# First attention batch begun inside the first expert stage, the code register load moved, and VectorE's order in batch 0 changed

### What does this kernel compute?

```python
def _L0_ffn_ref(x, router_W, router_b, W1, b1, W2, b2):
    probs = softmax(x @ router_W + router_b)
    gates = one_hot(argmax(probs)) * probs
    h = relu(x @ W1[e] + b1[e])            # for each expert e, 128 -> 512
    y = h @ W2[e] + b2[e]                  # 512 -> 128
    return sum_e(gates[e] * y)

def _linear_attention(x, wq, wk, wv, wo):  # 16 heads of 8
    q, k, v = x @ wq, x @ wk, x @ wv
    phi_q, phi_k = elu(q) + 1.0, elu(k) + 1.0
    kv, z = einsum('bshd,bshe->bhde', phi_k, v), sum(phi_k, axis=1)
    num = einsum('bshd,bhde->bshe', phi_q, kv)
    den = einsum('bshd,bhd->bsh', phi_q, z)[..., None] + 1e-06
    return (num / den) @ wo

def _L0_attn_ref(x, ...):
    x = x + _linear_attention(_layernorm(x, ln1_g, ln1_b), wq, wk, wv, wo)
    return x + _lookup_act(_layernorm(x, ln2_g, ln2_b) @ w1) @ w2

x = x + 0.5 * _L0_ffn_ref(_layernorm(x), ...)
x = x + _L0_attn_ref(_layernorm(x), ...)
x = x + 0.5 * _L0_ffn_ref(_layernorm(x), ...)
```

### What was edited?

Batch 0 is normalised by ScalarE and VectorE and turned by TensorE at tile 21 of the first expert stage instead of behind it. GpSimd brings batch 0 back ahead of the last three gathers and splits batch 1's, and its memset of xn moves behind batch 3's. VectorE takes batch 1 back at tiles 21 and 22 instead of 20 and 21. In the attention stage VectorE makes the query features of batch 0 and masks its key-value sums before it combines batch 2 and takes its statistics. In the second expert layer SyncE issues the weights of tiles 0 to 4 (SURE is 5) ahead of the register load of the codes, where it was tiles 0 to 2. The functions norm1, normal1 and turn1 keep their bodies and are defined earlier; the diff leaves that out.

```diff
@@ -24,7 +24,8 @@
 NV = NG * NE
 TPE = TOK // P
 UPTO = [(S * (g + 1) + NE * (P - 1)) // P for g in range(NG)]
-BACK = {16: (0, 1), 17: (2, 3), 20: (4, 5), 21: (6, 7)}
+BACK = {16: (0, 1), 17: (2, 3), 21: (4, 5), 22: (6, 7)}
+TURN_AT = NT - 2
 
 
 PARTS = 2
@@ -381,19 +382,19 @@
             sp.wait_ge(list_ready, 1)
             experts = load_list(sp, lists[0:1, 0, :], NE - 1)
             sp.wait_ge(b2_halved, 1)
-            for k in range(FIRST):
-                load_weights(Tile(k), experts[k])
-            sp.wait_ge(codes_ready, 1)
-            codes = load_list(sp, lists[0:1, 1, :], CODES - 1)
-            for g in range(NG):
-                sp.wait_ge(scattered[g], 16 * GT)
-            for k in range(FIRST, NT):
+            for k in range(NT):
                 t = Tile(k)
+                if k == SURE:
+                    sp.wait_ge(codes_ready, 1)
+                    codes = load_list(sp, lists[0:1, 1, :], CODES - 1)
+                    for g in range(NG):
+                        sp.wait_ge(scattered[g], 16 * GT)
                 if k >= UNROLL:
                     sp.wait_ge(out_done[t.ahead], 16 * t.round)
                     load_rows(sp, t, codes[k])
                     sp.wait_ge(y_ready, NT + 1 + k - UNROLL)
-                sp.wait_ge(xg_T, NT + max(1, k - LEAD))
+                if k >= SURE:
+                    sp.wait_ge(xg_T, NT + max(1, k - LEAD))
                 load_weights(t, experts[k])
             for u in range(UNROLL):
                 sp.wait_ge(out_done[u], 16 * uses(u))
@@ -539,10 +540,12 @@
                 g.tensor_scalar(eid[:, :], eidf[:, :], NE - 1.0, None, ALU.min).then_inc(eid_ready, 1)
                 pool.wait_ge(xn_stored, 16 * NG)
                 pool.wait_ge(src_ready, 1)
-                for k in range(NT):
+                for k in range(NT - 3):
                     gather(k)
-                g.memset(xn[:, :, :], 1.0).then_inc(fill_ready, 1)
                 pool.wait_ge(posu_ready, 1)
+                bring_back(0)
+                for k in range(NT - 3, NT):
+                    gather(k)
 
             def bring_back(group, part=range(GT)):
 
@@ -579,14 +582,15 @@
                         ).then_inc(out_done[t.ahead], 16)
 
             move_rows()
-            bring_back(0)
-            bring_back(1)
+            bring_back(1, range(GT // 2))
             normaliser(LN_AT["a", 0] - 1)
+            bring_back(1, range(GT // 2, GT))
             bring_back(2)
             normaliser(LN_AT["a", 1] - 1)
             bring_back(3, range(GT // 2))
             normaliser(LN_AT["a", 2] - 1)
             bring_back(3, range(GT // 2, GT))
+            g.memset(xn[:, :, :], 1.0).then_inc(fill_ready, 1)
             normaliser(LN_AT["a", 3] - 1)
             g.tensor_scalar(ew[:, :, B2_AT:W2_AT], ew[:, :, B2_AT:W2_AT], 0.5, None, ALU.mult).then_inc(b2_halved, 1)
             for b in range(B):
@@ -627,9 +631,23 @@
                 act.wait_ge(y_ready, 1 + k)
                 act.dma_start(slot_scr_v[:, k, :], ysb[:, k, :]).then_inc(y_stored[group_of(k)], 16)
 
...
             def experts(m):
                 for k in range(NT):
                     t = Tile(k)
+                    if m == 0 and k == TURN_AT:
+                        normal1(0)
                     if m == 0 and k >= 2:
                         store_slots(k - 2)
                     act.wait_ge(h_ps, m * NT + 1 + t.k)
@@ -660,21 +678,11 @@
             store_xn(NG - 1)
             exponentials()
             experts(0)
+            act.wait_ge(w_in, 16 * 10)
+            norm1(0)
             store_slots(NT - 2)
-            act.wait_ge(w_in, 16 * 10)
+            store_slots(NT - 1)
             act.wait_ge(ones_ready, 1)
-
...
 
             def attention_input(b):
 
@@ -717,9 +725,6 @@
                     A(actT[:, b % 2, c, :], level, ACT.Gelu_apprx_tanh, scale=0.1,
                       bias=gelu_bias[:, 0:1]).then_inc(act_ready, 1)
 
-            normal1(0)
-            store_slots(NT - 1)
-            norm1(0)
             take_kv(0)
             normal1(1)
             take_q(0)
@@ -885,6 +890,14 @@
                     last = mm(bank[4][:, 0:NT], inr[:, t, :], inq[:, t, :], start=t == 0, stop=t == T - 1)
                 last.then_inc(src_ps, 1)
 
...
             def experts(m, e):
                 def turn(k):
                     t = Tile(k)
@@ -927,6 +940,8 @@
                         turn(k + 2)
                     if k + 1 < NT and (m == 0 or k >= 1):
                         up(k + 1)
+                    if m == 0 and k == TURN_AT:
+                        turn1(0)
                     down(k)
 
             turn_xn(0, 0)
@@ -954,16 +969,10 @@
             pe.wait_ge(w_in, 16 * 10)
 
 
...
             def keys_values(b):
                 pe.wait_ge(h1T_ready, b + 1)
+                if b == 0:
+                    pe.wait_ge(y_ready, NT)
                 if b >= 1:
                     pe.wait_ge(v_out, b)
                 for bk, at, done in ((3, 0, k_ps), (4, D, v_ps)):
@@ -1039,7 +1048,6 @@
                 if part[-1] == GT - 1:
                     last.then_inc(w2_ps, 1)
 
-            turn1(0)
             keys_values(0)
             queries(0)
             for b in range(B):
@@ -1292,7 +1300,7 @@
                         normal(k + 3)
                     if k + 2 < NT:
                         take_x(k + 2)
-                    if m == 0 and k + 1 == NT:
+                    if m == 0 and k == TURN_AT:
                         first_rows()
                     if m == 1:
                         gate_rows(k)
@@ -1433,10 +1441,12 @@
 
             begin(1)
             phi_k(0)
+            phi_q(0)
+            mask_kv(0)
             begin(2)
-            phi_q(0)
             for b in range(B):
-                mask_kv(b)
+                if b >= 1:
+                    mask_kv(b)
                 if b >= 1:
                     begin2(b - 1)
                 divide(b)
```

More of the change, by code:

```diff
@@ L628, in store_slots, with norm1, normal1 @@
                 act.dma_start(slot_scr_v[:, k, :], ysb[:, k, :]).then_inc(y_stored[group_of(k)], 16)
+            def norm1(b):
+                act.wait_ge(h1T_ps, b + 1)
+                A(h1T[:, b % 2, :], bank[0][:, :], ACT.Identity, scale=gb[:, 0:1], bias=gb[:, 1:2]
+                  ).then_inc(h1T_ready, 1)
+            def normal1(b):
+                act.wait_ge(rstd_ready, LN_AT["a", b])
+                for t in range(b * GT, (b + 1) * GT if b else GT // 2):
+                    last = A(h1[:, b % 2, t % GT, :], x[:, t, :], ACT.Identity, scale=rstd[:, t, 1:2], bias=shift[:, t, 1:2])
+                last.then_inc(h1_ready, 1)
             def experts(m):
@@ L886, in sources, with turn1 @@
                 last.then_inc(src_ps, 1)
+            def turn1(b):
+                pe.wait_ge(h1_ready, b + 1)
+                if b == 0:
+                    pe.wait_ge(h1_half_ready, 1)
+                for j in range(GT):
+                    last = nc.tensor.transpose(bank[0][:, j * P:(j + 1) * P], h1[:, b % 2, j, :], ident[:, :])
+                last.then_inc(h1T_ps, 1)
             def experts(m, e):
```

### What does the profiler show before the change?

How to read it: one execution, slowest core, us unless ns; L and a number is a source line. 1 busy time by engine, 2 the same in 40 slices (tenths; PEclk the granted TensorE clock), 3 DMA queues, 4 the chain that set the end, 5 groups by cost and what they waited for, 6 DMA issues and landing times.

```text
span 226.7 us, 4532 instructions
## 1 busy us (share of the span) xinstructions
PE 191.6 (85%) x1403; PEld 157.1 (69%) x1403; DVE 126.7 (56%) x511; ACT 116.7 (51%) x329; POOL 121.9 (54%) x186
## 2 busy tenths in 40 slices
PE   5998689999999667589785999989888699999920
PEld 2944179999999545567553777786347699999920
DVE  3859412222264474948667799965515467777620
ACT  2690035666656497586868564321008266666610
POOL 6572677745878866493205342677720345555550
PEclk9969669999999999999999999999889999999995
DMA  5999697996742200799910000101163876765300
GB/s 152 317 351 341 179 374 257 290 362 215 268 151 58 58 27 25 330 418 419 413 55 0 0 4 9 42 28 51 51 216 90 318 244 238 236 240 169 106 0 0
DMA packets 29752, 40.26 MB, mean 178 GB/s; under 512 B 4229, under 2 KB 20392, under 8 KB 28704
## 3 DMA queue, kind: packets, MB, share of 16 engines
q1 hardware_dynamic: 20368, 32.07, 39.3%
q0 software_dynamic: 2496, 4.76, 7.4%
q10 hardware_dynamic: 6864, 3.14, 4.9%
HBM read 10.78 MB, written 14.46 MB: 111 GB/s over the span
## 4 chain that ended last, share of the span: by engine, by line
PE 46%; DVE 13%; DMA 10%; POOL 9%; ACT 8%; issue 5%; SPq 5%; POOLq 1%; ACTq 0%; DVEq 0%
PE bank L902 17%; PE bank L914 16%; SPq L317 4%; PE bank L1027 3%; DMA xn_scratch<-xn 3%; ACT xn L647 3%; DVE ysb L1426 2%; PE bank L1037 2%; DMA ewc_own<-ew 2%; PE bank L895 2%; DMA x<-in_L_attn_x_dram 2%; DVE stat L1118 2%; DMA Xg<-xn_scratch,srcu 2%; POOL row_scratch L568 2%; POOL rstd L476 2%
## 5 line engine op out<-in xcount | busy, mean ns | idle before, releaser
L637 ACT ACTIVATE hT<-bank,ewc_own 128x128 f32<-128x128 f32 x184 | 52.6, 369 | 60.6 <-PE bank L902 60.6
L902 PE MATMUL bank<-xT,ewc_own 128*128 128x128 f32 x368 | 50.3, 281 | 3.1 <-DMA ewc_own<-ew 2.4
L914 PE MATMUL bank<-ew,hT 128*128 x368 | 49.2, 277 | 1.3 <-ACT hT L637 1.3
L902 PEld LDWEIGHTS bank<-xT,ewc_own 128*128 128x128 f32 x368 | 45.7, 195 | 4.2 <-DMA ewc_own<-ew 3.8
L914 PEld LDWEIGHTS bank<-ew,hT 128*128 128x128 f32 x368 | 45.0, 193 | 2.1 <-issue 2.1
L576 POOL DMA_INDIRECT out_dram<-ysb,eqrq x23 | 22.5, 979 | 31.6 <-DVE ysb L1279 30.5
L532 POOL DMA_INDIRECT Xg<-xn_scratch,srcu x23 | 22.0, 958 | 13.8 <-PE bank L895 6.0
L778 PE MATMUL bank<-ones_bf 128*128 128x512 bf16 x72 | 23.7, 475 | 2.6 <-POOL ident L427 2.6
L1255 DVE TENSOR_TENSOR ysb<-bank,ewc_own 128x128 f32<-128x128 f32 x23 | 6.7, 292 | 28.6 <-PE bank L914 27.1
L568 POOL DMA_INDIRECT row_scratch<-pay,posu x16 | 15.8, 988 | 10.9 <-DVE posu L1220 7.6
L1037 PEld LDWEIGHTS bank<-w,actT 128*128 128x128 f32 x128 | 15.7, 192 | 5.1 <-ACT actT L717 3.2
(11 more groups left out here) (215 smaller groups left out, 310.6 us busy)
## 6 DMA issues: line engine op xcount, KB each, us to landing
ewc_own<-ew SPq DMA_DIRECT2D x46, 322.0 KB, 3.7
row_scratch<-xn SPq DMA_DIRECT2D x8, 1024.0 KB, 10.5
ew<-in_L_ffn_W_dram SPq DMA_DIRECT2D x1, 2048.0 KB, 11.3
ew<-in_L_ffn_W_dram SPq DMA_DIRECT2D x8, 256.0 KB, 8.3
slot_scratch<-ysb ACTq DMA_DIRECT2D x23, 64.0 KB, 1.5
eqrq<-row_scratch SPq DMA_DIRECT2D x15, 70.0 KB, 2.1
x<-in_L_attn_x_dram SPq DMA_DIRECT2D x4, 256.0 KB, 4.6
xn_scratch<-xn ACTq DMA_DIRECT2D x4, 256.0 KB, 7.0
```

Source lines behind the costliest of these rows:

```text
L637: last = A(hT[:, t.slot, c * P:(c + 1) * P], bank[2 + t.parity][:, c * P:(c + 1) * P], ACT.Relu, bias=ewc[t.ahead][:, B1_AT + c:B1_AT + c ...
L902: last = mm(bank[2 + t.parity][:, c * P:(c + 1) * P], ewc[t.ahead][:, c * P:(c + 1) * P], xT[:, t.slot, :], start=True, stop=True)
L914: last = mm(bank[4 + t.parity][:, 0:D], hT[:, t.slot, c * P:(c + 1) * P], ew[:, bass.ds(e[k], 1), W2_AT + c * D:W2_AT + (c + 1) * D].squee ...
```

### How long did it take before?

| | |
|---|---|
| median of 3 runs | 230.38 us (228.43 to 232.12) |
| the profiled execution's own time | 228.45 us |
| its span in the trace | 226.7 us |
| PE busy | 191.6 us (85%) |
| DVE busy | 126.7 us (56%) |
| ACT busy | 116.7 us (51%) |
| POOL busy | 121.9 us (54%) |
| chain that ended last | PE 46%, DVE 13%, DMA 10%, POOL 9%, ACT 8%, issue 5%, SPq 5% |

### What happened to the run time?

Run time went up by 1.6%.

| | before | after |
|---|---|---|
| median | 230.4 us (228.11 to 234.93, 10 runs) | 232.87 us (231.72 to 235.4, 10 runs) |
| ratio to before, 95% interval | | 1.0156 (1.0108 to 1.0205) |
| the profiled execution, and its span | 228.45, 226.7 us | 233.0, 231.3 us |
| PE busy | 191.6 us | 192.5 us |
| chain that ended last | PE 46%, DVE 13%, DMA 10%, POOL 9%, ACT 8%, issue 5%, SPq 5% | PE 48%, POOL 13%, DVE 12%, ACT 9%, issue 6%, DMA 6%, ACTq 3% |

The account below looks back on a forecast made before the run. The prediction took a relay of VectorE, GpSimd and ScalarE to bound attention, and PE's wait for weights the second expert stage. It summed 230.4 + 3.5 - 2.4 = 231.5 us, range 227.0 to 235.0.

Parts of the forecast that it names:

- The relay of VectorE, GpSimd and ScalarE: Attention stage: VectorE takes batch 2's statistics, GpSimd makes its factors, ScalarE normalises; this relay, not work, sets the time.
- Turning batch 0 early: End of first expert stage: keys and values can start about 1 us earlier than 77.89 us, which alone ends nothing.
- Batch 1's statistics end near 78.5 us: Attention stage: batch 1's return moves one tile later on VectorE, so its statistics end near 78.5 us instead of 75.76.
- 3.5 us lost in attention: Attention stage: batch 2 is normalised at 91.4 us instead of 86.78, 4.6 us late; 3.5 us counted as lost.
- should be absorbed: Attention stage: some of the 4.6 us delay vanishes, as the expert stage loses a short VectorE wait for returned rows.
- 2.4 us given back: Second expert stage: the 6.39 us register load moves behind weights 3 and 4; tile 5 waits near 179.5 instead of 181.90.
- The strongest other way: Attention stage: batch 1's rows return early, queries come before 82 us, VectorE hardly waits, 227 us; no separate chance given.

### Why was the prediction right, and where one term was wrong?

The main cause of the slowdown is VectorE's new order in batch 0. It puts the query features and masks ahead of batch 2's statistics, and the queries are ready only after ScalarE has normalised batch 1. In the changed kernel VectorE sat idle for 4.81 us, batch 2 was begun at 86.42 us instead of 80.89, and ScalarE normalised it at 91.82 us instead of 86.78. That order alone, put into the kernel before, made it 1.79% slower (interval 0.95 to 2.64%), as much as the whole change (1.56%, interval 1.08 to 2.05%). With the order kept and only ScalarE's two steps exchanged, queries ahead of normalising batch 1, the ratio fell to 1.0021 (0.9974 to 1.0068). So what costs is mainly the wait for the input of the work in front. The work itself, 1.1 us, made batch 2 0.6 us late in that trace (normalised at 15.40 us against 14.76, counted from the start of the experts' last up product).

- The relay of VectorE, GpSimd and ScalarE bounds the attention stage, and a late start of batch 2 passes through to the end: right. The 5.0 us by which batch 2 was normalised later were still 4.8 us at batch 3 and up to the second layer.
- Turning batch 0 early ends nothing by itself: in line with the traces, but not run by itself. Keys and values started 1.5 us earlier, counted from the last up product of the experts, where about 1 us was forecast. With ScalarE's steps exchanged they were 1.3 us early, and batch 2 was normalised no earlier than before.
- Batch 1's statistics end near 78.5 us, the queries are out near 84.4, batch 2 is begun at 85.5 and normalised at 91.4 us: measured 78.86, 85.44, 86.42 and 91.82. Of each of these, 1.15 us is not the change's, as the expert stage ran that much later in this execution; without it they are 77.7, 84.3, 85.3 and 90.7. The statistics were ready earlier than forecast, but GpSimd, which was still issuing batch 2's returned rows, took them up 0.74 us later (79.60 us). And from beginning batch 2 to normalising it took 5.4 us, not the 5.9 of before. That the queries came where they were forecast is in part luck.
- 3.5 us lost in attention: right in size, partly by luck. From the last up product to the first quantising it was 46.73 us instead of 43.04, so 3.7 lost. The forecast had batch 2 4.6 us late and took off 1.1 us that "should be absorbed", without working it out; batch 2 was 3.9 us late, and only 0.2 was absorbed. In one profile each, undoing VectorE's order gives back 2.3 of the 3.7 and undoing the late return of batch 1 gives back 1.2; the two share one wait and need not add up.
- 2.4 us given back by issuing two more weights ahead of the register load: this is the step that failed. The wait for weights did go: in the kernel before TensorE waited 1.73 us for them ahead of tile 3, and with the load moved no tile behind tile 0 waited for weights, tile 5 neither, for which the forecast had a wait left. But the sum took that wait for the only one. With the load moved alone, tile 5 came 1.15 us earlier, counted from tile 0, and the ratio was 0.997 (0.9919 to 1.0022), a gain that the runs can't tell from none. Two things ate the rest. ScalarE took 6.07 us instead of 4.92 to issue the row loads while SyncE issued weights, so the first activation came 1.1 us later. And the forecast's base was a long one: in the execution that it was read from, one weight copy landed 4.59 us after its issue and tile 5 came 12.77 us after tile 0, while the kernel with VectorE's order alone, whose SyncE code is that of before, had 2.46 and 12.06 us. In the changed kernel's profile even the 1.15 us shrank to 0.2, since TensorE had the lower clock from tile 0's down product on (1.86 us for it instead of 1.15). TensorE had waited 1.16 us there; with the load moved alone it waited 1.20 us at the same place and kept the full clock, so this part may be chance. Of the six profiles with the moved load, four have 11.62 to 11.86 us from tile 0 to tile 5, and the two with the lower clock there 12.56 and 12.72.
- The strongest other way, 227 us if the queries came before 82 us and VectorE hardly waited: it did not happen in the change. Made to happen by exchanging ScalarE's steps (queries out at 80.76 us, 0.92 us of wait), it gave 229.83 us, level with before: its 3 us of gain were not there either.

The time, 232.87 us, lies 1.4 us above the 231.5 of the forecast and inside its range. The second expert stage gave back 1.15 us in the profile with the load moved alone and 0.2 us in that of the changed kernel, 1.3 and 2.2 us less than the 2.4 forecast, which is enough to account for it.

What stays open: the changed kernel with VectorE's order undone was still 1.01% slower (interval 0.32 to 1.69%), though the medians of all runs, 231.31 us against 231.11, hardly differ. Its trace shows GpSimd making batch 2's factors late, behind batch 1's, for 1.5 us, and 1.6 us lost at the lower clock behind 128 us. That dip stands in three of the eight profiles, each time at the same four products, which then took 3.14 to 3.40 us instead of 1.88. The three are the kernels in which batch 0 is turned early and batch 2 is not held back by VectorE's order; the five others, in which TensorE had waited the same 2.3 us just before, kept the full clock there. The mean granted clock of whole executions hints the same way: 0.952 (19 executions of the kernel before) against 0.936 and 0.949 with the order undone and with ScalarE's steps exchanged, and 0.958 (13) against 0.953 and 0.950 with the return undone, without and with the order, while the load moved alone had 0.955. But single executions of one kernel differ by up to 0.04, and the order alone, without the early turn, had 0.948. So the early turn may cost some clock; no run had it alone, and this is not shown.

### What carries over to other kernels?

VectorE worked its list in order here: it sat idle for 4.81 us, though batch 2's statistics stood next in line and, by an estimate, could have begun at about 81.1 us (the last issue at 78.58 plus 2.5 us to landing, the median of this transfer in the profile). By the Trainium skill, PSUM — Partial Sum Buffer, section "Engine vs sequencer instructions", "ScalarE/VectorE/GpSimdE queues are strict FIFO."; the trace agrees. So before a step is pulled forward, look up when its last input is ready on the engine that makes it, and move the maker's step first: here exchanging two steps on ScalarE brought the kernel from 1.56% slower to 0.21% (interval -0.26 to 0.68%). And where a wait on the chain is removed, price what the engines next to it were doing at that time, as the gain ends at the first of them: here ScalarE's issuing, which left 1.15 of 2.4 us.

### What did the runs show of the hardware?

Eight small row loads issued by ScalarE took 4.92 and 4.91 us in the two profiles in which SyncE loaded registers behind its third weight copy, and 6.02 to 6.20 us in the six in which it went on issuing weight copies. Loading the first list of 23 values into SyncE's registers took 2.01 us in the kernel before; loading the second, also of 23, took 6.39 us there, while transfers were under way, and 6.39 us again with VectorE's order alone. Only the times were seen, not the reason.

TensorE's granted clock fell to 0.66 of full speed over stretches of 5 us in the attention stage (full speed is 2.4 GHz, the lower level 1.2), and batch 0's keys and values then took 3.68 us instead of 2.05. With VectorE's order alone TensorE had waited 0.87 us ahead of them, exactly as in the kernel before, where the clock stayed at full. The profiles of the kernel before and of the one with the register load alone show no such stretch between 75 and 160 us; each of the six others shows one at least, so the same products can differ by 1.6 us from one profile to another.
